# Second chunk's rounds of a tensor-product kernel as a TensorE loop of two turns, and the first output over 640 folded pairs

## The chip, the cores and the metric

The kernel runs on one core of one Trainium2 chip. TensorE (PE, with its weight loads as PEld), VectorE (DVE), ScalarE (ACT), GpSimd (POOL) and SyncE (SP) each follow their own instruction stream; semaphores order them against each other. The metric is the device time of one execution in microseconds, lower is better. The kernel before takes 154.6 us, the median of three runs from 154.34 to 154.69.

## What is computed

For each of 512 batches the input is 32 fields of 32 dimensions, `r[b, field, d]`. Two layers follow, each an outer product over fields, kept separate for each dimension, and a matrix:

```
x = inputs
for W in (W0, W1):                 # W0: 1024 x 128, W1: 4096 x 128
    z = einsum('bhd,bmd->bhmd', inputs, x).reshape(b, 32 * prev, 32)
    x = einsum('bpd,pj->bjd', z, W)
    res.append(x)
out = sum(concatenate(res, axis=1), axis=-1)    # 512 x 256
```

Because the output is summed over dimensions, the first layer's half of it needs only the Gram matrix of the fields, the sum over d of `r[u,d] r[h,d]`, times W0. That matrix is symmetric: of its 1024 entries 528 differ. The second layer's half needs the sum over d of products of three fields, the "cubes", times a table made of W0 and W1.

## The kernel before, in words

Everything is fp32, and each matmul of the source is two matmul records and two weight loads in the trace. The work has four parts.

First, tables are made of W0 and W1 (lines 587 to 618, "staged" products, copied by ScalarE at L478 and sent through HBM by SP). Second, the batches are worked through in 16 rounds ("octs") of 32 batches, eight in each of two chunks. Third, after each chunk comes its output, `output(c)`. Between the first chunk's rounds and its output stand the `natural_products`.

A round (`cubes(o)`, line 661) has three groups of matmuls. The first tile makes the cubes of near pairs: in the first chunk with full 128x128 matmuls (L645), in the second with 32 small 64x64 ones (`first_tile_squares`, L657, 64 records). The second tile (L677, L679) has 16 matmuls of 64 columns, the narrow tile (L692) eight with 48 columns of weights. The weights of these groups are products of fields made by VectorE (`products`, lines 391 to 422, buffers z1, z2 and xe by the round's parity), the moving data are the batches in `xb`, a ring of four buffers that GpSimd's DMAs fill (L335) once the round that used the buffer has ended. ScalarE copies the results from PSUM to t1, t2 and te (L493 or L501, L508, L516) and the x part of the narrow weights to xe (L485). So TensorE waits in each round for xb, z1, free t1 banks, z2, a free t2 bank, xe twice (ze_made and xe_copied) and the te bank. The program of the rounds is written out: 16 times the same, with constants in the waits.

An output accumulates the cube sum over 32 slots of t1 (L703), 16 of t2 (L707) and four of `te_slots` (L714) in the left 256 columns of the bank `acc_ps`, and then the square sum over `GRAM_SLOTS` = 8 slots of 128 Gram entries each (L717) in the right 256 columns: all 1024 pairs (u, h), with W0's rows as they are. te reaches `te_slots` and `gram` by way of HBM: SP stores te to `d_te` after the chunk's last round (L267), waits for the landing, loads the slots (L276) and then `gram` in one DMA of runs of 4 KB (L280). When the output is done, ScalarE copies the bank to `out_sb` in one piece (L523), and SP stores its two halves (L285, L286).

Nothing plans the order: each engine works through its own list, and SP's list is one queue, in which a wait holds back everything behind it.

Of the kernel before, what the change touches and what calls it, by code (L numbers as in the profile page):

```python
# [30 lines left out]
SLOTS_EACH = FIELDS // SLOT_GROUPS  # L31
GRAM_SLOTS = 8

# [13 lines left out]

def late_kernel(nc, x_dims, w0_turned, w0_rows, w1, out):
    with ExitStack() as ctx:
        def sb(name, shape, dt=F32):  # L50
            return ctx.enter_context(nc.sbuf_tensor(name, shape, dt))

        def sem(name):
            return ctx.enter_context(nc.semaphore(name))
# [9 lines left out]
        te = sb("te", [P, FIELDS, SIDE_B])  # L64
        gram = sb("gram", [P, 2, GRAM_SLOTS, SIDE_B])
        v1 = sb("v1", [P, FIELDS, J])
# [11 lines left out]
        te_slots = w0_sb[:, :, :].rearrange("p v h -> p (v h)").rearrange("p (c k b) -> p c k b", c=2, k=SLOTS_EACH)  # L78
        w_rows_sb = sb("w_rows_sb", [P, GRAM_SLOTS, J])
        w_cross = sb("w_cross", [P, FIELDS, FIELDS])  # L80
# [12 lines left out]
        te_ps = ctx.enter_context(nc.psum_tensor("te_ps", [P, 512], F32))  # L93
        acc_ps = ctx.enter_context(nc.psum_tensor("acc_ps", [P, 512], F32))
        staged_ps = [te_ps] + t1_ps + t2_ps
        natural_ps = [t1_ps[0], t1_ps[1], t2_ps[0], t1_ps[2], t1_ps[3], t2_ps[1], te_ps]
# [10 lines left out]
        w1_loaded = [sem(f"w1_loaded{k}") for k in range(PIECES)]  # L107
        w_rows_loaded = sem("w_rows_loaded")
        x_loaded = [sem(f"x_loaded{n}") for n in range(X_PARTS)]
        zeros_made = sem("zeros_made")  # L110
# [23 lines left out]
        z1_made = sem("z1_made")  # L134
        z2_made = sem("z2_made")
        t1_done = sem("t1_done")
        t2_done = sem("t2_done")
# [7 lines left out]
        t_used = sem("t_used")  # L145
        acc_done = sem("acc_done")
        acc_copied = sem("acc_copied")
        out_stored = sem("out_stored")
# [5 lines left out]
        CROSS_OPS = (1, 3, 5, 6)  # L154
        NEAR_STORES, EXTRA_STORES = 8, 4
        LATER = (CHUNK_OCTS, CHUNK_OCTS + 1)
# [4 lines left out]
        def _(sp):  # L161
# [101 lines left out]
            def store_te(c):  # L263
                sp.wait_ge(te_copied, CHUNK_OCTS * (c + 1))
                for side in range(2):
                    rows = slice(side * 64, side * 64 + X_COLS)
                    sp.dma_start(d_te[side].rearrange("e h b -> e (h b)"),  # L267
                                 te[rows, :, :].rearrange("p h b -> p (h b)")).then_inc(te_stored, 16)
                sp.wait_ge(te_stored, 32 * (c + 1))
                if c > 0:  # L270
                    sp.wait_ge(acc_done, c)
                R = FIELDS * SIDE_B
                S = X_COLS * R
                slots = bass.AP(d_te.tensor, d_te.offset + FIELDS * R,
                                [[SLOTS_EACH * SIDE_B, P], [S, 2], [1, SLOTS_EACH * SIDE_B]])
                sp.dma_start(te_slots.rearrange("p c k b -> p c (k b)"), slots)\  # L276
                    .then_inc(te_slots_loaded, 16)
                grams = bass.AP(d_te.tensor, d_te.offset,
                                [[GRAM_SLOTS * SIDE_B, P], [S, 2], [1, GRAM_SLOTS * SIDE_B]])
                sp.dma_start(gram[:, :, :, :].rearrange("p c k b -> p c (k b)"), grams).then_inc(gram_loaded, 16)  # L280

            def store_out(c):
                sp.wait_ge(acc_copied, c + 1)
                cols = slice(c * CHUNK_B, (c + 1) * CHUNK_B)
                sp.dma_start(out[J:2 * J, cols], out_sb[:, 0, :]).then_inc(out_stored, 16)  # L285
                sp.dma_start(out[0:J, cols], out_sb[:, 1, :]).then_inc(out_stored, 16)  # L286
# [21 lines left out]
            load_extra()  # L308
            sp.dma_start(w_rows_sb[:, :, :].rearrange("p k j -> p (k j)"), w0_rows).then_inc(w_rows_loaded, 16)
            for n in range(2, X_PARTS):  # L310
# [28 lines left out]
        def _(dve):  # L339
# [84 lines left out]
            def add_extra():  # L424
                dve.wait_ge(ve_loaded, 16 * 2)
                dve.tensor_tensor(ve, ve, moved_e, ALU.add).then_inc(ve_added, 1)

            def v_piece(n, flipped):
                of = (flip1 if flipped else v1) if n < NATURAL1 else (flip2 if flipped else v2)
                k = n if n < NATURAL1 else n - NATURAL1  # L430
                return of[:, k * FOUR:(k + 1) * FOUR, :].rearrange("p h j -> p (h j)")
# [27 lines left out]
            add_flipped(NATURAL1 + NATURAL2 - 1)  # L459
            add_extra()  # L460
            for o in range(CHUNK_OCTS, OCTS):
                products(o)

        @block.scalar
        def _(act):
# [85 lines left out]
        def _(pe):  # L551
# [96 lines left out]

            def first_tile_squares(o):
                banks = [first_tile_bank(2 * o + row) for row in range(2)]  # L650
                for g in range(OCT):
                    for row in range(2):
                        rows = slice(row * 64, row * 64 + 64)
                        batches = xb[o % RING][rows, 2 * row:2 * row + 2, g, :]
                        for col in range(2):
                            pairs = slice(col * 64, col * 64 + 64)
                            last = pe.matmul(banks[row][pairs, g * 64:(g + 1) * 64], z1[o % 2][rows, g, pairs], batches,  # L657
                                             start=True, stop=True, tile_position=(row * 64, col * 64))
                last.then_inc(t1_done, 2)

            def cubes(o):
                r, rb = o % 2, o % RING
                pe.wait_ge(xb_loaded[rb], 16 * GROUP_B * (o // RING + 1))
                pe.wait_ge(z1_made, Z1_OPS * (o + 1))
                if o // CHUNK_OCTS in SQUARES:
                    first_tile_squares(o)
                else:
                    first_tile(o)
                pe.wait_ge(z2_made, o + 1)
                if o >= 2:  # L670
                    pe.wait_ge(t2_copied, o - 1)
                else:
                    staged_out(t2_ps[o])
                for g in range(OCT):
# [7 lines left out]
                pe.wait_ge(ze_made, o + 1)  # L682
                pe.wait_ge(xe_copied, o + 1)
                if o >= 1:
                    pe.wait_ge(te_copied, o)
                else:
                    staged_out(te_ps)
                for i in range(QUAD):
# [7 lines left out]
            def output(c):  # L696
                pe.wait_ge(t1_copied, 2 * CHUNK_OCTS * (c + 1))
                pe.wait_ge(t2_copied, CHUNK_OCTS * (c + 1))
                cube, square = acc_ps[:, 0:CHUNK_B], acc_ps[:, CHUNK_B:2 * CHUNK_B]
                for h in range(FIELDS):  # L700
# [9 lines left out]
                if c == 0:  # L710
                    pe.wait_ge(ve_added, 1)
                    pe.wait_ge(w_rows_loaded, 16)
# [44 lines left out]
```

## Time and profile before

| | us |
|---|---|
| median of three runs | 154.6 |
| the profiled execution | 154.76 |
| its span, first to last instruction | 152.7 |
| TensorE matmul busy | 147.3 (96%) |
| TensorE weight load busy | 114.9 (75%) |
| VectorE busy | 64.3 (42%) |
| ScalarE busy | 59.7 (39%) |
| GpSimd busy | 36.1 (24%) |

The profile shows one execution. Times count from the first instruction of the span, in microseconds unless marked ns; the time of an execution is some 2 us longer than its span. Lines (L657) are lines of the kernel before. A busy TensorE is not TensorE at its peak, since matmuls overlap each other. The clock granted to TensorE is full over the whole span. In this execution the second chunk's rounds run from 97.46 to 123.33 us, and its output from there to the last copy.

### The profile page before, as it was taken

What the parts mean: (1) busy time and instruction counts of PE and PEld (TensorE: products, weight loads), DVE (VectorE), ACT (ScalarE), POOL (GpSimd) and SP (SyncE); (2) the same over time, 40 slices, a digit from 0 to 9 for tenths busy, and PEclk for the clock granted to TensorE, in tenths of its full rate; (3) what the DMA queues carried; (4) which work ended last, traced back from release to release, by engine and by line L of the source; (5) the groups of instructions that cost most, each with busy time, mean ns of one, the idle gap of its engine ahead of it and who ended that gap; (6) DMA issues with size and microseconds to landing.
All of it is one profiled execution on the core that took longest, in us unless ns stands there. A gap on an engine that the chain in (4) does not pass through costs nothing.

```text
span 152.7 us, 4010 instructions
## 1 busy us (share of the span) xinstructions
PE 147.3 (96%) x1756; PEld 114.9 (75%) x1756; DVE 64.3 (42%) x125; ACT 59.7 (39%) x109; POOL 36.1 (24%) x77
## 2 busy tenths in 40 slices
PE   6999999999999999999999999999989999999991
PEld 5742444699999998434888888898978988888880
DVE  0924900057677730799996000089997000000000
ACT  3076678666766665000100000198866730000001
POOL 8994000024444444400000000055730000000000
PEclk9999999999999999999999999999999999999999
DMA  5999999928999984999937300004110048537001
GB/s 168 340 316 336 261 233 310 302 54 340 318 283 289 345 296 100 366 307 314 416 103 267 145 4 0 0 26 122 39 39 4 4 94 210 112 129 288 0 0 69
DMA packets 17425, 28.05 MB, mean 184 GB/s; under 512 B 1984, under 2 KB 10432, under 8 KB 16960
## 3 DMA queue, kind: packets, MB, share of 16 engines
q1 hardware_dynamic: 15360, 25.69, 53.3%
q0 software_dynamic: 2048, 2.10, 5.1%
q8 instruction: 14, 0.23, 0.6%
q14 instruction: 3, 0.02, 0.0%
HBM read 17.30 MB, written 10.49 MB: 182 GB/s over the span
## 4 chain that ended last, share of the span: by engine, by line
PE 96%; issue 1%; ACT 0%; POOL 0%; POOLq 0%
PE acc_ps L703 18%; PE t_ps L645 10%; PE t_ps L677 10%; PE te_ps L692 9%; PE acc_ps L707 9%; PE t_ps L657 6%; PE acc_ps L717 5%; PE t_ps L623 4%; PE t_ps L609 4%; PE t_ps L617 4%; PE acc_ps L585 4%; PE t_ps L592 3%; PE t_ps L628 2%; PE acc_ps L714 2%; PE t_ps L679 1%; PE t_ps L600 1%
## 5 line engine op out<-in xcount | busy, mean ns | idle before, releaser
L335 POOL DMA_DIRECT2D xb<-x_dims x64 | 31.5, 500 | 75.3 <-PE te_ps L692 75.1
L703 PE MATMUL acc_ps<-t,v 128*128 128x256 f32 x128 | 28.2, 381 | 0.0
L703 PEld LDWEIGHTS acc_ps<-t,v 128*128 128x128 f32 x128 | 24.2, 190 | 4.2 <-issue 1.0
L402 DVE TENSOR_TENSOR z<-x 128x384 f32<-128x384 f32 x16 | 8.9, 557 | 43.1 <-PE t_ps L679 38.1
L415 DVE TENSOR_TENSOR z<-x 128x1024 f32<-128x1024 f32 x16 | 19.5, 1217 | 0.0
L501 ACT ACTIVATE t<-t_ps 128x512 f32<-128x512 f32 x16 | 8.7, 596 | 26.7 <-PE t_ps L657 26.7
L679 PE MATMUL t_ps<-xb,z 128*64 128x64 f32 x256 | 18.3, 225 | 0.0
L677 PE MATMUL t_ps<-xb,z 128*64 128x64 f32 x256 | 18.3, 225 | 0.0
L677 PEld LDWEIGHTS t_ps<-xb,z 128*64 128x64 f32 x256 | 16.1, 138 | 1.5
L692 PE MATMUL te_ps<-xb,xe 128*48 128x128 f32 x256 | 16.7, 273 | 0.0
L645 PE MATMUL t_ps<-xb,z 128*128 128x128 f32 x128 | 16.3, 281 | 0.0
L645 PEld LDWEIGHTS t_ps<-xb,z 128*128 128x128 f32 x128 | 15.0, 192 | 1.8 <-issue 1.8
L679 PEld LDWEIGHTS t_ps<-xb,z 128*64 128x64 f32 x256 | 16.1, 138 | 0.0
L707 PE MATMUL acc_ps<-t,v 128*128 128x256 f32 x64 | 14.1, 379 | 0.0
L692 PEld LDWEIGHTS te_ps<-xb,xe 128*48 128x48 f32 x256 | 13.5, 124 | 0.0
L707 PEld LDWEIGHTS acc_ps<-t,v 128*128 128x128 f32 x64 | 12.2, 190 | 1.6
L485 ACT ACTIVATE xe<-x 128x256 f32<-128x256 f32 x16 | 6.4, 408 | 13.0 <-DMA x<-x_dims 13.0
L516 ACT ACTIVATE te<-te_ps 128x512 f32<-128x512 f32 x16 | 9.6, 597 | 4.3 <-PE te_ps L692 4.3
L493 ACT ACTIVATE t<-t_ps 128x512 f32<-128x512 f32 x16 | 9.6, 597 | 4.2 <-PE t_ps L645 4.2
L523 ACT ACTIVATE out_sb<-acc_ps 128x512 f32<-128x512 f32 x2 | 1.2, 592 | 25.5 <-PE acc_ps L717 25.5
L508 ACT ACTIVATE t<-t_ps 128x512 f32<-128x512 f32 x16 | 9.6, 599 | 4.0 <-PE t_ps L679 4.0
L410 DVE TENSOR_TENSOR z<-x 128x512 f32<-128x512 f32 x16 | 10.9, 683 | 0.0
(63 smaller groups left out, 157.0 us busy)
## 6 DMA issues: line engine op xcount, KB each, us to landing
d_te<-te SPq DMA_DIRECT2D x4, 768.0 KB, 10.0
w_sb<-w SPq DMA_DIRECT2D x8, 256.0 KB, 5.3
xb<-x_dims POOLq DMA_DIRECT2D x64, 32.0 KB, 4.7
x<-x_dims SPq DMA_DIRECT2D x4, 512.0 KB, 8.6
v<-d_row SPq DMA_DIRECT2D x1, 2048.0 KB, 9.9
gram<-d_te SPq DMA_DIRECT2D x2, 1024.0 KB, 5.8
d_row<-te SPq DMA_DIRECT2D x4, 256.0 KB, 3.3
d_flip<-te SPq DMA_DIRECT2D x4, 256.0 KB, 3.3
```

The costliest lines, as they stand in the source:

```text
L335: pool.dma_start(xb[r][rows, b, :, :].rearrange("p g f -> p (g f)"), x_dims[rows, cols])\
L410: dve.tensor_tensor(z1[r][:, :, 64:128].rearrange("p g (n i m) -> p g n i m", n=4, i=4), eight[:, :, :, 0:4].unsqueeze(4).broadcast_to(shape),
L415: dve.tensor_tensor(z2[r][:, :, :].rearrange("p g (n i m) -> p g n i m", n=2, i=8), half[:, :, :, 0:8].unsqueeze(4).broadcast_to(shape), h ...
L493: act.activation(t1[:, :, at:at + QUAD_B], t1_ps[quad % 4][:, :].rearrange("p (b h) -> p h b", h=FIELDS), ACT.Copy).then_inc(t1_copied, 1)
L508: act.activation(target, t2_ps[o % 2][:, :].rearrange("p (c b s) -> p s c b", c=2, s=HALF), ACT.Copy)\
L516: act.activation(te[:, :, at:at + QUAD_B], te_ps[:, :].rearrange("p (b h) -> p h b", h=FIELDS), ACT.Copy).then_inc(te_copied, 1)
L645: last = pe.matmul(bank[:, :].rearrange("p (q i n) -> p q i n", q=2, i=QUAD)[:, :, i, :], z1[o % 2][:, g, :], xb[o % RING][:, :, g, :], st ...
L677: pe.matmul(batches[0:64], z2[r][:, g, 0:64], xb[rb][:, :, g, HALF:FIELDS], start=True, stop=True, tile_position=(0, 0))
L679: last = pe.matmul(batches[64:128], z2[r][:, g, 64:128], xb[rb][:, :, g, 0:HALF], start=True, stop=True, tile_position=(0, 64))
L692: last = pe.matmul(batches[:, :, i, :], xe[r][:, g, :], xb[rb][:, :, g, :], start=True, stop=True, tile_position=(0, side * 64))
L703: pe.matmul(cube, v1[:, h, :], t1[:, h, :], start=(h == 0), stop=False)
L707: last = pe.matmul(cube, v2[:, s, :], t2[:, s, :], start=False, stop=False)
```

## The change

It does two things and what follows from them.

The second chunk's eight rounds become a loop of TensorE's own program, `pe.Fori(0, 2)`, with four rounds written out in its body, one for each buffer of the `xb` ring. What a wait needs now depends on the turn, so its value is worked out from the loop's register; one increment of a new semaphore, `round_begun`, stands between a round's first three waits and its matmuls. The other engines' programs of the rounds stay as they are. The groups of matmuls move to functions of their own and do the same as before.

The square sum is taken over folded pairs. The symmetric Gram matrix is covered in blocks of eight fields: block row q is taken from column 8q on. That is 640 pairs with 5 slots in place of 1024 with 8. The host lays out W0's rows to match, twice: the row of (u, h), and the row of (h, u) or zeros within the diagonal block; VectorE adds the two once (`fold_rows`). `gram` is then loaded by eight DMAs of SP per chunk, four for each half of the batches, in runs of 1 KB and, for q = 2, of 512 bytes. With that, the second output's cube sum goes to a bank of its own (`t2_ps[0]`); its end is signalled by `cube_done`, before the gram matmuls, and the copy to `out_sb` and the stores are made in two halves, cube first.

```diff
-GRAM_SLOTS = 8
+GRAM_SLOTS = 5
...
+        cube_ps = [acc_ps, t2_ps[0]]
...
-                grams = bass.AP(d_te.tensor, d_te.offset,
-                                [[GRAM_SLOTS * SIDE_B, P], [S, 2], [1, GRAM_SLOTS * SIDE_B]])
-                sp.dma_start(gram[:, :, :, :].rearrange("p c k b -> p c (k b)"), grams).then_inc(gram_loaded, 16)
+                own = d_te[:, 0:FIELDS, :, :].rearrange("c (q m) h b -> q c m (h b)", q=BLOCKS)
+
+                def load_gram(q, side, rows, slots):
+                    width = len(slots) * SIDE_B
+                    source = own[q, side, :, q * EIGHT * SIDE_B:].rearrange("m (g n) -> m g n", n=width)
+                    target = gram[rows, side, slots.start:slots.stop, :].rearrange("p k b -> p (k b)")
+                    sp.dma_start(target, source).then_inc(gram_loaded, 16)
+
+                for side in range(2):
+                    load_gram(0, side, slice(0, 128), range(0, 2))
+                    load_gram(1, side, slice(0, 96), range(2, 4))
+                    load_gram(3, side, slice(96, 128), range(2, 4))
+                    load_gram(2, side, slice(0, 128), range(4, 5))
...
             def store_out(c):
+                cols = slice(c * CHUNK_B, (c + 1) * CHUNK_B)
+                sp.wait_ge(cube_copied, c + 1)
+                sp.dma_start(out[J:2 * J, cols], out_sb[:, 0, :]).then_inc(out_stored, 16)
                 sp.wait_ge(acc_copied, c + 1)
-                cols = slice(c * CHUNK_B, (c + 1) * CHUNK_B)
-                sp.dma_start(out[J:2 * J, cols], out_sb[:, 0, :]).then_inc(out_stored, 16)
                 sp.dma_start(out[0:J, cols], out_sb[:, 1, :]).then_inc(out_stored, 16)
...
+            def fold_rows():
+                dve.wait_ge(w_rows_loaded, 16)
+                dve.tensor_tensor(w_rows_sb[:, 0, :, :], w_rows_sb[:, 0, :, :], w_rows_sb[:, 1, :, :], ALU.add)\
+                    .then_inc(w_rows_folded, 1)
...
             def copy_acc(c):
+                if c == 0:
+                    act.wait_ge(acc_done, 1)
+                else:
+                    act.wait_ge(cube_done, c + 1)
+                    act.wait_ge(out_stored, 32 * c)
+                act.activation(out_sb[:, 0, :], cube_ps[c][:, 0:CHUNK_B], ACT.Copy).then_inc(cube_copied, 1)
                 act.wait_ge(acc_done, c + 1)
-                if c > 0:
-                    act.wait_ge(out_stored, 32 * c)
-                act.activation(out_sb[:, :, :].rearrange("p k b -> p (k b)"), acc_ps[:, :], ACT.Copy).then_inc(acc_copied, 1)
+                act.activation(out_sb[:, 1, :], acc_ps[:, CHUNK_B:], ACT.Copy).then_inc(acc_copied, 1)
...
+            def cubes_of_turn(k, turn):
+                r, o = k % 2, CHUNK_OCTS + k + RING * turn
+                pe.wait_ge(xb_loaded[k], 16 * GROUP_B * (CHUNK_OCTS // RING + turn + 1))
+                pe.wait_ge(z1_made, Z1_OPS * (o + 1))
+                pe.wait_ge(t1_copied, 2 * o - 2)
+                pe.sem_inc(round_begun, 1)
+                first_tile_squares(k)
+                pe.wait_ge(z2_made, o + 1)
+                pe.wait_ge(t2_copied, o - 1)
+                second_tile(r, k)
+                pe.wait_ge(ze_made, o + 1)
+                pe.wait_ge(xe_copied, o + 1)
+                pe.wait_ge(te_copied, o)
+                narrow_tile(r, k)
...
-                cube, square = acc_ps[:, 0:CHUNK_B], acc_ps[:, CHUNK_B:2 * CHUNK_B]
+                cube, square = cube_ps[c][:, 0:CHUNK_B], acc_ps[:, CHUNK_B:2 * CHUNK_B]
...
                 for s in range(SLOTS_EACH):
-                    pe.matmul(cube, ve[:, s, :], te_slots[:, :, s, :], start=False, stop=(s == SLOTS_EACH - 1))
-                pe.wait_ge(gram_loaded, 16 * (c + 1))
+                    last = pe.matmul(cube, ve[:, s, :], te_slots[:, :, s, :], start=False, stop=(s == SLOTS_EACH - 1))
+                last.then_inc(cube_done, 1)
+                pe.wait_ge(gram_loaded, 16 * GRAM_LOADS * (c + 1))
                 for s in range(GRAM_SLOTS):
-                    last = pe.matmul(square, w_rows_sb[:, s, :], gram[:, :, s, :],
+                    last = pe.matmul(square, w_rows_sb[:, 0, s, :], gram[:, :, s, :],
                                      start=(s == 0), stop=(s == GRAM_SLOTS - 1))
...
-            for o in range(CHUNK_OCTS, OCTS):
-                cubes(o)
+            with pe.Fori(0, CHUNK_OCTS // RING) as turn:
+                for k in range(RING):
+                    cubes_of_turn(k, turn)
             output(1)
```

## Rows read from the trace of the kernel before

**Rows 1.** The page's part 1: busy us, share of the span, instructions.

```profile
PE 147.3 (96%) x1756; PEld 114.9 (75%) x1756; DVE 64.3 (42%) x125; ACT 59.7 (39%) x109; POOL 36.1 (24%) x77
```

**Rows 2.** Table by stretch, rounds of the second chunk: length, engines' busy time, clock, DMA.

```profile
100.50:103.55 3.05, 3.05 (x117) 2.80 (x119) 2.81 (x7) 2.85 (x6) 1.97 (x4) 1.00 0.22 66
...
109.64:112.75 3.11, 3.11 (x117) 2.86 (x120) 2.81 (x7) 2.56 (x5) 1.96 (x4) 1.00 0.17 48
112.75:116.57 3.82, 3.35 (x116) 2.96 (x119) 2.79 (x6) 2.58 (x5) 0.00 (x0) 1.00 0.05 10
116.57:120.27 3.70, 3.37 (x117) 2.98 (x119) 2.04 (x4) 2.58 (x5) 0.00 (x0) 1.00 0.02 4
...
sum 25.87, PE 25.07 PEld 22.78 DVE 16.81 ACT 19.53 POOL 7.84; mean PE 3.13 PEld 2.85 DVE 2.10 ACT 2.44 POOL 0.98
```

**Rows 3.** The chain that ended last, in order of time: start, length, what.

```profile
94.00 3.45 PE acc_ps L717 x16
...
112.75 0.84 PE t_ps L657 x45
113.59 0.47 issue
...
116.57 1.07 PE t_ps L657 x59
117.64 0.33 issue
...
145.98 3.47 PE acc_ps L717 x16
149.47 0.60 ACT out_sb L523
```

**Rows 4.** The page's part 3, DMA queues: packets, MB, share of 16 engines.

```profile
q8 instruction: 14, 0.23, 0.6%
```

**Rows 5.** Three lines, 97 to 124 us, TensorE's sequencer: count, ns, first and last start.

```profile
L671 PEldq EVENT_SEMAPHORE  x8: 51/51/51, 98.1 to 120.9; - x8
...
L685 PEldq EVENT_SEMAPHORE  x8: 51/51/51, 98.9 to 121.7; - x8
...
L635 PEldq EVENT_SEMAPHORE  x14: 51/51/51, 99.4 to 119.3; - x14
```

**Rows 6.** DMA rate in 40 slices, 115.2 to 116.8 us, then 119.1 to 120.4.

```profile
GB/s 0 0 410 0 0 0 0 0 0 0 0 0 0 0 0 0 0 0 0 0 0 0 0 0 0 0 0 0 0 0 0 0 0 0 0 0 0 0 0 0
...
GB/s 0 0 504 0 0 0 0 0 0 0 0 0 0 0 0 0 0 0 0 0 0 0 0 0 0 0 0 0 0 0 0 0 0 0 0 0 0 0 0 0
```

**Rows 7.** VectorE in order of time, 85 to 124 us: start, length, what [idle before].

```profile
99.75 0.56 DVE L402 TENSOR_TENSOR z<-x 128x384 f32<-128x384 f32 x1 [17.18 <-PE t_ps L679]
...
101.03 1.22 DVE L415 TENSOR_TENSOR z<-x 128x1024 f32<-128x1024 f32 x1
```

**Rows 8.** SP's DMA issues by line: ns min/median/max, first and last start.

```profile
L209 SPq DMA_DIRECT2D d_flip<-te x4: 575/790/832, 23.0 to 27.6; - x4
...
L280 SPq DMA_DIRECT2D gram<-d_te x2: 470/471/472, 80.2 to 134.8; - x2
...
L285 SPq DMA_DIRECT2D out<-out_sb x2: 357/357/357, 102.0 to 150.1; - x2
L286 SPq DMA_DIRECT2D out<-out_sb x2: 433/433/433, 102.4 to 150.5; - x2
```

**Rows 9.** The page's part 6: DMA issues, KB each, median us to landing.

```profile
xb<-x_dims POOLq DMA_DIRECT2D x64, 32.0 KB, 4.7
...
gram<-d_te SPq DMA_DIRECT2D x2, 1024.0 KB, 5.8
```

**Rows 10.** The page's part 5, a copy of 256 columns: busy us, mean ns, idle before.

```profile
L485 ACT ACTIVATE xe<-x 128x256 f32<-128x256 f32 x16 | 6.4, 408 | 13.0 <-DMA x<-x_dims 13.0
```

**Rows 11.** Weight loads in order of time, 93 to 101 us: start, length, what.

```profile
98.48 0.13 PEld L677 LDWEIGHTS t_ps<-xb,z 128*64 128x64 f32 x1
...
100.43 0.68 PEld L657 LDWEIGHTS t_ps<-xb,z 64*64 64x64 f32 x40 [0.18 <-issue]
```

More of the change, by code:

```diff
@@ L45, with k31_kernel @@
 SQUARES = (1,)
-def late_kernel(nc, x_dims, w0_turned, w0_rows, w1, out):
+def k31_kernel(nc, x_dims, w0_turned, w0_rows, w1, out):
     with ExitStack() as ctx:
@@ L64, in late_kernel @@
         te = sb("te", [P, FIELDS, SIDE_B])
-        gram = sb("gram", [P, 2, GRAM_SLOTS, SIDE_B])
+        gram = sb("gram", [P, 2, GRAM_SLOTS + 3, SIDE_B])
         v1 = sb("v1", [P, FIELDS, J])
@@ L78, in late_kernel @@
         te_slots = w0_sb[:, :, :].rearrange("p v h -> p (v h)").rearrange("p (c k b) -> p c k b", c=2, k=SLOTS_EACH)
-        w_rows_sb = sb("w_rows_sb", [P, GRAM_SLOTS, J])
+        w_rows_sb = sb("w_rows_sb", [P, 2, GRAM_SLOTS, J])
         w_cross = sb("w_cross", [P, FIELDS, FIELDS])
@@ L108, in late_kernel @@
         w_rows_loaded = sem("w_rows_loaded")
+        w_rows_folded = sem("w_rows_folded")
         x_loaded = [sem(f"x_loaded{n}") for n in range(X_PARTS)]
@@ L135, in late_kernel @@
         z2_made = sem("z2_made")
+        round_begun = sem("round_begun")
         t1_done = sem("t1_done")
@@ L146, in late_kernel @@
         acc_done = sem("acc_done")
+        cube_done = sem("cube_done")
+        cube_copied = sem("cube_copied")
         acc_copied = sem("acc_copied")
@@ L154, in late_kernel @@
         CROSS_OPS = (1, 3, 5, 6)
-        NEAR_STORES, EXTRA_STORES = 8, 4
+        NEAR_STORES, EXTRA_STORES, GRAM_LOADS = 8, 4, 8
         LATER = (CHUNK_OCTS, CHUNK_OCTS + 1)
@@ L308, in _ @@
             load_extra()
-            sp.dma_start(w_rows_sb[:, :, :].rearrange("p k j -> p (k j)"), w0_rows).then_inc(w_rows_loaded, 16)
+            sp.dma_start(w_rows_sb[:, :, :, :].rearrange("p n k j -> p (n k j)"), w0_rows).then_inc(w_rows_loaded, 16)
             for n in range(2, X_PARTS):
@@ L460, in _ @@
             add_extra()
+            fold_rows()
             for o in range(CHUNK_OCTS, OCTS):
@@ L647, in first_tile @@
                     last.then_inc(t1_done, 1)
[L649 to L659, printed above, removed]
             def cubes(o):
@@ L664, in cubes @@
                 pe.wait_ge(z1_made, Z1_OPS * (o + 1))
[L665 to L668, printed above, removed]
+                first_tile(o)
                 pe.wait_ge(z2_made, o + 1)
@@ L673, in cubes, with first_tile_squares, second_tile @@
                     staged_out(t2_ps[o])
+                second_tile(r, rb)
+                pe.wait_ge(ze_made, o + 1)
+                pe.wait_ge(xe_copied, o + 1)
+                if o >= 1:
+                    pe.wait_ge(te_copied, o)
+                else:
+                    staged_out(te_ps)
+                narrow_tile(r, rb)
+            def cubes_of_turn(k, turn):
[8 more added lines that the diff above has]
+                second_tile(r, k)
+                pe.wait_ge(ze_made, o + 1)
+                pe.wait_ge(xe_copied, o + 1)
+                pe.wait_ge(te_copied, o)
+                narrow_tile(r, k)
+            def first_tile_squares(k):
+                banks = [t1_ps[(2 * k + row) % 4] for row in range(2)]
+                for g in range(OCT):
+                    for row in range(2):
+                        rows = slice(row * 64, row * 64 + 64)
+                        batches = xb[k][rows, 2 * row:2 * row + 2, g, :]
+                        for col in range(2):
+                            pairs = slice(col * 64, col * 64 + 64)
+                            last = pe.matmul(banks[row][pairs, g * 64:(g + 1) * 64], z1[k % 2][rows, g, pairs], batches,
+                                             start=True, stop=True, tile_position=(row * 64, col * 64))
+                last.then_inc(t1_done, 2)
+            def second_tile(r, rb):
                 for g in range(OCT):
@@ L681, in cubes, with narrow_tile @@
                 last.then_inc(t2_done, 1)
[L682 to L687, printed above, removed]
+            def narrow_tile(r, rb):
                 for i in range(QUAD):
@@ L711, in output @@
                     pe.wait_ge(ve_added, 1)
-                    pe.wait_ge(w_rows_loaded, 16)
+                    pe.wait_ge(w_rows_folded, 1)
                 for s in range(SLOTS_EACH):
-                    pe.matmul(cube, ve[:, s, :], te_slots[:, :, s, :], start=False, stop=(s == SLOTS_EACH - 1))
-                pe.wait_ge(gram_loaded, 16 * (c + 1))
+                    last = pe.matmul(cube, ve[:, s, :], te_slots[:, :, s, :], start=False, stop=(s == SLOTS_EACH - 1))
+                last.then_inc(cube_done, 1)
+                pe.wait_ge(gram_loaded, 16 * GRAM_LOADS * (c + 1))
                 for s in range(GRAM_SLOTS):
-                    last = pe.matmul(square, w_rows_sb[:, s, :], gram[:, :, s, :],
+                    last = pe.matmul(square, w_rows_sb[:, 0, s, :], gram[:, :, s, :],
                                      start=(s == 0), stop=(s == GRAM_SLOTS - 1))
@@ L742 @@
     w0 = np.asarray(L0_rec_W0)
+    table = w0.reshape(FIELDS, FIELDS, J)
+    rows = np.zeros((2, P, GRAM_SLOTS, J), np.float32)
+    for q, first, slots in ((0, 0, (0, 1)), (1, 0, (2, 3)), (3, 96, (2, 3)), (2, 0, (4,))):
+        for m in range(EIGHT):
+            for k in range(FIELDS - q * EIGHT):
+                u, h = q * EIGHT + m, q * EIGHT + k
+                p, slot = divmod(m * (FIELDS - q * EIGHT) + k, len(slots))
+                rows[0, first + p, slots[slot]] = table[u, h]
+                if k >= EIGHT:
+                    rows[1, first + p, slots[slot]] = table[h, u]
     arrays = {
@@ L745 @@
         "w0_turned": w0.T,
-        "w0_rows": w0.reshape(P, GRAM_SLOTS * J),
+        "w0_rows": rows.transpose(1, 0, 2, 3).reshape(P, 2 * GRAM_SLOTS * J),
         "w1": np.asarray(L0_rec_W1).reshape(FIELDS, P, J).transpose(1, 0, 2),
@@ L753 @@
     out = nc.dram_tensor("out", (2 * J, BATCH), F32, kind="ExternalOutput").ap()
-    late_kernel(nc, *args, out)
+    k31_kernel(nc, *args, out)
     result = run_bass_kernel_spmd(nc, [arrays], core_ids=[0])
```

## The prediction

> **What bounds the kernel now.** I read four views. First the page: TensorE (PE) has work for 147.3 of 152.7 us, 96% [rows 1], and no other engine for half of them. So a microsecond counts where it is taken from TensorE's own row, or after its last matmul; work of another engine counts only where TensorE comes to wait for it. Then the table by stretch, one stretch for each of the eight rounds of the second chunk [rows 2]: undisturbed rounds last 3.045 us, the fifth 3.11, the sixth 3.82, the seventh 3.70. The eight together last 25.87 us; eight at 3.045 would be 24.36, so 1.51 us are lost here, and VectorE and ScalarE are busy for at most 2.9 us in a round. Third, the chain in order of time [rows 3]: in the sixth and seventh round TensorE stops within the 64 small matmuls of the first tile, after 45 and after 59 of them, for 0.47 and 0.33 us, and the reason is "issue": no semaphore holds it.
>
> Fourth, the instruction packets. Queue 8 moved 14 packets, 0.23 MB [rows 4], 16.4 KB each. TensorE has 3512 matmul and weight-load records [rows 1] and a few of its sequencer in each round (30 in these eight [rows 5]), so a packet is some 250 instructions. Between the two stops lie 19 + 32 + 16 + 59 = 126 matmuls with their weight loads, 252 instructions, and some four sequencer rows: one packet of 256. The stops are places where the next block of program had not come. The packets start at 115.28 and 119.17 us [rows 6], 3.9 us apart, and the stops end at 114.06 and 117.98, 3.92 apart. So a block takes 3.9 us when the engine waits for it, and only one is on its way at a time. A round is 224 instructions and some four sequencer rows, 228 in 3.045 us; 256 take 3.42. The program is used up faster than it comes, by 0.5 us in each block; the first four rounds live on what came during the slow output matmuls.
>
> **The change part by part.** The profiled execution took 154.76 us (span 152.7); the median of the runs shown is 154.6, 0.16 less. I count against 154.76.
>
> *Fewer slots of the first output.* Each output has 8 slots at two matmul records, 16 records in 3.45 and 3.47 us [rows 3]. Five slots take 10/16: 2.16 and 2.17. Both stretches stand on the chain: -1.29 and -1.30 us.
>
> *The folding of the weight rows* is one VectorE addition, 128x640. Nearest rows: VectorE is idle for 17.18 us before the second chunk's third round [rows 7]; 1024 columns took it 1.22 us in the same group, so 640 take some 0.8 (an estimate in proportion), and vanish there. Without that cover they would cost 0.8.
>
> *Eight gram loads in place of one.* Behind the one load of before nothing waits but the slots' matmuls, and on SP the output's stores. One issue took 0.47 us and started at 134.8 [rows 8]; it landed 5.8 us later [rows 9]. Eight at 0.47 with gaps of 0.04 start the last at 138.4; landed at 144.2. They are needed at 145.98. The slack is 1.8 us, and it moves with the rounds, since the chain of stores starts from the last round. Upper end: an issue of 0.83 us, the longest of a like row [rows 8], puts the last at 140.9 and lands it at 146.7: 0.7 late. By the diff the bytes shrink from 1024 to 640 KB, so a landing over 5.8 us isn't likely, although the runs become 1 KB and 512 B. I take 0, by the nearest row, the gram load itself. In the first output the load started at 80.2, so even the upper end is there by 93. The Trainium skill, on its page "DMA: Bandwidth & Descriptors", under "Rules for kernel authors", advises to join many small transfers into a large one, which speaks against this edit; the slack above is what it would have to eat.
>
> *The cube sum in its own bank, copied early.* Today one copy of 512 columns follows the last matmul (0.60 us [rows 3]), then two stores, 0.36 us of issue for the first and 0.04 of gap before the second [rows 8]. Afterwards the cube half is copied and stored while the gram matmuls run (2.2 us of cover, against 0.41 + 0.36). Behind the last matmul remain a copy of 256 columns, 0.41 by the nearest row [rows 10], and one store. Off the end: 0.19 + 0.40 = 0.59 us. Ends: 0.2 if the single store lands no sooner, 0.7. The first output's copy becomes two as well, 0.82 for 0.59 on ScalarE, in the second round, where it has 0.2 us free [rows 2] and each of its copies is due a round later.
>
> *The loop.* It is worth at most the 1.51 us. The body has four rounds; with about nine sequencer instructions more in each (eight waits, an increment, and arithmetic for their values, less the four of now) a round is some 237 and the body 950 instructions, under four blocks. The first turn must fetch them as today. The first four rounds lost nothing today, the fifth 0.06; with 4% more instructions the shortage comes a little sooner, and I leave 0.3 us in the first turn (ends 0 and 0.9, the size of one stop and its refill). The second turn runs over the same blocks. If they are still there it loses nothing: -1.2 us (-0.6 to -1.5). No backward branch of TensorE is in this trace, so this is the step with least behind it. From below: an instruction that its sequencer handles alone, 51 ns [rows 5], hidden by the lead below. From above: a full block wait, 3.9 us. I take the lower, because all a stop shows is a block that had never been loaded. The Trainium skill, on "Runtime: NRT & Kernel Launch" under "Instruction fetch mechanics", gives TensorE room for 2048 instructions, refilled in blocks of 256, and by that the body stays; the same section warns that a taken branch out of a window of two blocks forces a fetch before execution goes on, and by that it would not. By the first the sum is the one below, by the second it is rival 1's. The trace agrees with the blocks of 256 and shows no branch.
>
> When these stops go, what is late next? Not VectorE or ScalarE: the second round holds 3.05 us with 2.81 and 2.85 us of their work in it [rows 2]. Not the x loads: after a round's end POOL issues four in 2 us [rows 2], landing 4.7 us after issue [rows 9], and three rounds, 9.1 us, pass until their use.
>
> *Waits for register values.* A wait holds back every later instruction of TensorE, and ScalarE's copies and VectorE's products wait for those; its values are worked out by the sequencer. Today its waits take 51 ns each [rows 5] and hide because it runs ahead: the wait for the second tile was handled at 98.1 while that tile's first weights loaded at 98.48 [rows 11], and the wait for the next round at 99.4 with that round's weights at 100.43. So the lead is some 0.4 us ahead of the second tile and 1.0 at a round's end. With one or two arithmetic instructions each, two waits before the second tile make four to six instructions, 0.2 to 0.3 us: just hidden. A round's end has three waits, an increment and the branch: ten instructions, 0.5: hidden. I take 0. Below zero nothing is to be had here, since the four of today are hidden too. The upper end: all 15 to 25 of a round on the path, 0.8 to 1.3 us a round, is excluded by a lead that exists; at twice 51 ns each, 0.2 us would show before the second tile and up to 0.4 before the narrow one (three waits, a lead between the two above): 5 us in eight rounds at most.
>
> Sum: 1.29 + 1.30 + 0.59 + 1.2 = 4.38; 154.76 - 4.38 = 150.4, and 150.2 from the median. I say **150.3 us**.
>
> **The rivals.**
> 1. *The second turn fetches again, with a stop at the branch* (other side). The branch goes to a block that is gone: 3.9 us less the lead of 1.0, 2.9 lost at one place. With no lead left, three crossings of the second turn lose 0.6 each (3.9 less 256/237 of 3.045), 1.8, and the first turn 0.3: 5.0 in place of 1.51. 154.76 - 3.18 + 3.5 = 155.1. It decides the sign once the loop loses more than 3.2 us. For it: fetching is one block ahead, which looks like a small store. Against it: nothing in the trace drops a block. The two-block rule that the Trainium skill states (above) is this mechanism.
> 2. *The loop doesn't do what it says*: blocks are fetched again, but ahead of time, also at the branch. Stops stay as they are: 154.76 - 3.18 = 151.6.
> 3. *The sequencer becomes the bound*: register waits use up the lead. At 0.2 us a round, 1.6: 152.0; at 0.6 a round 155.2. For: the margin before the second tile is 0.1 us. Against: the lead of 1 us at the round's end, and four waits a round that cost nothing today.
> 4. *Late gram loads*, 0.7: 151.1.
>
> **How the numbers follow.** Forecast 0.56; rival 1 0.14; rival 2 0.10; rival 3 0.14 (most of it between 151.2 and 153); rival 4 0.06. The forecast alone spans 149.6 to 151.2: 0.7 at most in the tail and the first turn either way. To hold 8 in 10, the range takes in rivals 2 and 4 and most of 3: **149.6 to 153.2**; rival 1 stays out. Faster by over 0.2% (0.3 us, what a measurement of this kernel can tell from no change), so below 154.3: 0.56 + 0.10 + 0.06 + 0.11 of rival 3 + 0.01 of rival 1 = 0.84. Slower, above 154.9: 0.11. Between: 0.05.
>
> **What would show it.** Right: the gram matmuls come 10 and 10 and last 2.16 us each; rounds five to eight of the second chunk last 3.05 us and have no "issue"; queue 8 moves 10 or 11 packets in place of 14 [rows 4], none of them in the second turn; the last copy is 256 columns wide with one store behind it. Wrong: a stop at the seam between fourth and fifth round (rival 1), packets at the same 3.9 us through the second turn (2), a gap at the same place in each round, before the second or the narrow tile (3), a wait of the gram matmuls on a DMA (4). A gain under 2 us would mean that the loop costs what the slots give.

## The result, and the profile after

The changed kernel takes 149.22 us (median of four runs, 148.88 to 149.94), the kernel before 154.64; the ratio is 0.965, with a 95% interval from 0.960 to 0.970. The forecast was 150.3 us with a range from 149.6 to 153.2: the direction is as forecast, the gain is 5.4 us where the sum had 4.4, and the time lies 0.4 us under the range. Three later runs of the kernel before lie over 1.5% above the fastest of their series, count as slow, and are left out of the spreads and means given below.

The profiled execution of the changed kernel took 149.07 us. From its page, the parts that answer to [rows 1] and [rows 4]:

```profile
span 147.3 us, 4018 instructions
...
PE 143.4 (97%) x1744; PEld 111.7 (76%) x1744; DVE 65.2 (44%) x126; ACT 59.9 (41%) x111; POOL 36.4 (25%) x77
...
q8 instruction: 10, 0.16, 0.5%
```

TensorE has twelve matmul records fewer (six in each output), and its program came in 10 packets instead of 14. Its chain in order of time, start and length, as [rows 3]:

```profile
1.31 4.61 PE acc_ps L611 x12
...
28.58 1.78 PE t_ps L671 x16
...
93.17 2.16 PE acc_ps L762 x10
...
104.46 1.32 PE t_ps L717 x61
...
142.57 2.17 PE acc_ps L762 x10
144.76 0.38 ACT out_sb L549
```

The Gram matmuls are down from 3.45 and 3.47 us to 2.16 and 2.17, as worked out. After the last matmul comes a copy of 0.38 us instead of 0.60. The first two lines hold what the prediction did not look at. In the kernel before they read:

```profile
1.31 5.45 PE acc_ps L585 x12
...
29.42 1.78 PE t_ps L645 x16
```

The warm-up, twelve matmul records of one shape ahead of the first product that the change does not touch, took 5.45 us there and 4.61 here, and the first round begins 0.84 us earlier for it. Next the second chunk's rounds, as [rows 2]:

```profile
95.32:98.37 3.05, 3.05 (x117) 2.80 (x119) 0.76 (x3) 1.58 (x3) 0.00 (x0) 1.00 0.03 5
...
104.46:107.74 3.28, 3.28 (x117) 2.98 (x119) 2.84 (x7) 2.58 (x5) 1.96 (x4) 1.00 0.20 49
107.74:110.78 3.04, 3.04 (x116) 2.79 (x118) 2.80 (x7) 2.56 (x5) 1.96 (x4) 1.00 0.16 38
...
116.88:119.92 3.04, 3.04 (x113) 2.79 (x113) 0.00 (x0) 2.26 (x4) 0.00 (x0) 1.00 0.00 0
sum 24.60, PE 24.60 PEld 22.53 DVE 16.87 ACT 19.57 POOL 7.85; mean PE 3.08 PEld 2.82 DVE 2.11 ACT 2.45 POOL 0.98
```

The first turn has one short loss, 0.23 us in its last round; the second turn, from 107.74, has none, and no stop stands at the seam between the two. The DMA queues of the two turns say why. First turn (95.32 to 107.74 us):

```profile
q0 software_dynamic: 371, 0.39, 11.9%
q1 hardware_dynamic: 288, 0.26, 6.1%
q8 instruction: 3, 0.05, 1.9%
q14 instruction: 1, 0.01, 0.3%
```

Second turn (107.74 to 119.92 us), where this one queue moved anything:

```profile
q0 software_dynamic: 141, 0.14, 4.5%
```

Three blocks of TensorE's program in the first turn, none in the second. (The packet of q14 is half the size of those of [rows 4]; the page of the kernel before has such packets too, and whose program they carry the view does not say.)

The pair of profiles adds up in this way. Start 0.84; first output 1.29; rounds 25.87 - 24.60 = 1.27; second output 1.30; behind the last matmul 154.76 - 149.45 = 5.31 before and 149.07 - 144.74 = 4.33 after, 0.98. Together 5.68, and the two executions differ by 5.69.

### The profile page after: what moved, and what is told of

Same layout as the page of the kernel before. It is cut to its first block, busy times and chain, and to the rows that moved or that the text cites. A ratio compares the mean times of both kernels' runs of the same rounds, so it can differ in the third digit from the quotient of the medians.

```text
span 147.3 us, 4018 instructions
## 1 busy us (share of the span) xinstructions
PE 143.4 (97%) x1744; PEld 111.7 (76%) x1744; DVE 65.2 (44%) x126; ACT 59.9 (41%) x111; POOL 36.4 (25%) x77
## 3 DMA queue, kind: packets, MB, share of 16 engines
q0 software_dynamic: 2048, 2.10, 5.2%
## 4 chain that ended last, share of the span: by engine, by line
PE 97%; POOL 0%; ACT 0%; issue 0%; POOLq 0%
PE t_ps L671 11%; PE t_ps L725 11%; PE acc_ps L747 10%; PE t_ps L747 10%; PE te_ps L736 9%; PE t_ps L717 6%; PE t_ps L751 5%; PE acc_ps L751 5%; PE t_ps L649 4%; PE t_ps L635 4%; PE t_ps L643 4%; PE t_ps L618 3%; PE acc_ps L611 3%; PE acc_ps L762 3%; PE t_ps L654 2%; PE t_ps L626 1%
## 5 line engine op out<-in xcount | busy, mean ns | idle before, releaser
L747 PE MATMUL acc_ps<-t,v 128*128 128x256 f32 x64 | 14.1, 381 | 0.0
L747 PE MATMUL t_ps<-t,v 128*128 128x256 f32 x64 | 14.1, 381 | 0.0
L747 PEld LDWEIGHTS acc_ps<-t,v 128*128 128x128 f32 x64 | 12.1, 190 | 2.4 <-issue 0.8
L747 PEld LDWEIGHTS t_ps<-t,v 128*128 128x128 f32 x64 | 12.1, 190 | 1.8 <-issue 0.2
L460 DVE TENSOR_TENSOR v<-t_ps,v 128x512 f32<-128x512 f32 x11 | 7.5, 686 | 7.1 <-PE t_ps L649 7.0
```

The lines of the kernel that those rows point to most:

```text
L747: pe.matmul(cube, v1[:, h, :], t1[:, h, :], start=(h == 0), stop=False)
```

## The experiments

Three theories stood against each other for the part that the sum lacked. A: the warm-up's length is chance, the same for both kernels. B: the change, its loop above all, makes TensorE's clock rise earlier. D: the stops of the kernel before vary between executions, so that a profile with few of them understates what the loop removes. Where a text on record speaks of the clock's rise, it is the moment at which the trace's own record of the granted clock begins, at 1.00 (2.4 GHz): 6.60 us in the profile of the kernel before, 4.90 in that of the changed one. For the time ahead of it the trace holds no value, and the tables print 1.00 there as well; that the clock is full is shown from that moment on, not over the whole span.

### The parts alone

The change without the loop, the same calls written out with constants:

```diff
-            with pe.Fori(0, CHUNK_OCTS // RING) as turn:
+            for turn in range(CHUNK_OCTS // RING):
                 for k in range(RING):
                     cubes_of_turn(k, turn)
...
-                pe.sem_inc(round_begun, 1)
```

> The change without the loop: five slots, eight gram loads, the cube sum in its own bank, and the second chunk's rounds written out with constant waits. If the terms add: 1.29 + 1.30 + 0.69 = 3.28 us less than before, 1.27 more than the changed kernel, with stops of the kind 'issue' in rounds five to seven and 14 instruction packets. If the loop did more than remove those stops (or the eight loads cost something that it hides), the difference to the changed kernel is not 1.27 but further from it by over 0.5.

And the kernel before with the loop alone:

```diff
-            for o in range(CHUNK_OCTS, OCTS):
-                cubes(o)
+            with pe.Fori(0, CHUNK_OCTS // RING) as turn:
+                for k in range(RING):
+                    cubes_of_turn(k, turn)
```

> The kernel before with the loop alone: eight slots, one gram load, one copy of the output. If the terms add: 1.27 us less than before, second chunk's rounds 24.6 us together, 10 instruction packets, output as before (3.45 us of gram matmuls each, a copy of 512 columns). If the loop's gain hangs on the shorter output ahead of it, the first turn has more stops and the rounds last 25.0 or more.

On the same chip stood the two kernels unchanged:

> The kernel before, unchanged, for another sample of the moment at which TensorE's clock rises. In the profile of before it rose at 6.60 us and the twelve warm-up matmul records took 5.45 us; in the profile of the change it rose at 4.90 us and they took 4.61. Theory A (the moment is chance, the same for both kernels): the warm-up group takes anything between about 4.5 and 5.5 us here, and the runs of one kernel differ by up to 0.9 us from each other. Theory B (the change moved the moment): 5.4 to 5.5 us again, and runs within 0.3 us.

> The changed kernel, unchanged. Theory A: warm-up group between 4.5 and 5.5 us, runs spread by up to 0.9 us, and over many runs a mean gain of 4.55 us over the kernel before (1.29 + 1.30 + 1.27 + 0.69, as the two profiles differ after the warm-up). Theory B: 4.6 us again and a mean gain of 5.4.

Medians: before 154.67 us (153.84 to 155.25), unchanged copy of it 154.78 (ratio 1.001, 0.998 to 1.004), loop alone 153.19 (0.991, 0.988 to 0.995), slots and tail alone 150.57 (0.976, 0.970 to 0.981), both 149.26 (0.969, 0.964 to 0.974). The product of the two parts is 0.967: they add up within the intervals. The kernel without the loop still has a stop, in its chain:

```profile
111.33 0.97 PE t_ps L716 x54
112.30 0.60 issue
```

and its program still comes in 14 packets, by its page:

```profile
q8 instruction: 14, 0.23, 0.6%
```

In the kernel with the loop alone the eight rounds, as one stretch of the table (columns as in [rows 2]), are

```profile
97.03:121.69 24.66, 24.64 (x897) 22.48 (x897) 16.84 (x30) 19.50 (x38) 7.84 (x16) 1.00 0.12 34
```

and 10 packets carry its program, as in the full change. 24.66 us with the longer output ahead of it, against 24.60 in the full change: the loop's gain does not hang on the folded slots. In microseconds the loop alone gave 1.5 in the median, and 1.3 on top of the other part (150.57 to 149.26), where 1.27 was expected. The other part gave 4.1 where 3.28 was expected. Its profile (150.65 us, 4.11 under that of the kernel before) shows where the rest lies. Its eight rounds, with the program written out as before, are

```profile
96.10:121.42 25.32, 24.71 (x897) 22.55 (x897) 16.83 (x30) 19.59 (x39) 7.84 (x16) 1.00 0.12 35
```

or 0.55 us less than in [rows 2], by one stop instead of two; behind the last matmul come 4.43 us, 0.90 less than before where the expectation had 0.69, and the start gives 0.07. So the stops moved with no loop to remove them. Runs of the kernel before lie up to 2.1 us apart on one chip (154.18 to 156.30 in 17 runs).

### A longer warm-up with a gate

To free the comparison from the warm-up, both kernels got a longer one and a gate ahead of the first product ("pinned" below): in the first pair 18 warm-up matmuls and a wait for the last piece of W1, in the second pair, shown here, 30 and a wait for the second part of the input:

```diff
-WARM = 6
+WARM = 30
...
                 pe.wait_ge(w_cross_cleared, BLOCKS)
+                pe.wait_ge(x_loaded[1], 16)
```

> The kernel before with 18 warm-up matmuls in place of 6 and with the first real product held until the last piece of W1 has landed (some 12 us): the first real matmul no longer depends on when the clock rises. Its own time means little (several us more than before); it is one half of a pair. Both theories: the runs of it lie closer together than those of the kernel before (2.7 us from lowest to highest over 19 runs) if the rising clock makes that spread, and as far apart if something else does.

> The changed kernel with the same two edits, the other half of the pair. What the change does after the start, by the profiles: 1.30 + 1.30 for the slots, 1.23 for the rounds, 0.73 behind the last matmul within the span and 0.26 outside of it, 4.8 us. Theory A (the 0.84 us of the warm-up in the profiled pair was chance) and theory B (the change moves the clock's rise) both expect 4.8 here; a difference of 5.4, as between the medians of the unpinned kernels (154.67 and 149.24), would mean that the rest comes from neither, but from a place behind the start.

> A later pin, since in the first pair the warm-up ended at 10.9 and 12.2 us, by the clock and not by the load. Now 30 warm-up matmuls, over at 14.7 us with an early rise of the clock and at 16.9 with a late one, and the first product held until the second part of the input has landed (some 16.8 us). If the rising clock makes the spread of the kernel before (standard deviation 0.65 us over 36 runs), it is 0.3 or less here; if the spread stays at 0.6, it comes from elsewhere.

> The changed kernel with the same pin. If all of the difference behind the start is what the profiles show (slots, rounds, tail, 4.8 us), the pair differs by 4.8, and what the unpinned kernels differ by beyond it (5.4 in the mean) belongs to the start. If the pair differs by 5.4 as well, a part of the gain lies behind the start and I have not found it.

First pair: medians 160.07 and 155.30 us, but the profiles show that the gate did not do its work: the first product follows right on the warm-up, at 12.23 and 10.94 us. Second pair: 165.59 (165.33 to 166.25) and 161.13 (160.62 to 161.24). There too the first product follows on the warm-up, at 17.15 and 16.62 us, so the start is not taken out, and 0.5 us of the profiled pair still lies in it. The means differ by 4.7 us in either pair; how much of that is the start's these pairs do not show. Nor do they show its share of the spread: the standard deviation of the kernel before is 0.35 us with the second pin and 0.38 without it on the same chip, that of the changed kernel 0.24 over five runs. Besides, 24 more matmuls ahead move the rounds against the blocks of program, and both kernels have other stops now. The chain of the kernel before with this pin:

```profile
115.92 0.76 issue
...
120.35 0.51 issue
```

and of the changed kernel with it:

```profile
114.21 0.31 issue
...
118.34 0.49 issue
```

The changed kernel stops here in its first turn: its third and fourth round last 3.68 and 3.84 us, 1.4 us lost where it lost 0.23 unpinned; its second turn again loses nothing (3.05 us in each of its four rounds). The eight rounds take 26.79 us in the kernel before and 25.80 in the changed one, so the loop gives 1.0 here. That the first turn's price hangs on where the blocks' borders fall is argued.

### Fewer warm-up matmuls

```diff
-WARM = 6
+WARM = 4
```

> The changed kernel with 4 warm-up matmuls in place of 6. Eight records at half clock end near 4.7 us, so the first products start at some 5.1 us, when W1's first piece is there. If the clock rises late (6.6 us), 0.8 us less than the changed kernel, since the half-speed time is spent on real work; if it rises early (4.9), no difference, because W1's last piece lands near 12 us and holds the products. Theory A: about 0.4 us less on average, 148.8; theory B: no difference, 149.2.

> The kernel before with 4 warm-up matmuls in place of 6; the changed kernel with 4 takes 148.9 in the mean. If the rest of the difference (0.6) belongs to the time at which the clock rises, it goes away where the start no longer hangs on it: 148.9 + 4.8 = 153.7, a gain of 1.1 on the kernel before. If it lies behind the start: 154.4, a gain of 0.45 as for the changed kernel.

The changed kernel with four: 148.87 us (148.71 to 149.28) where the kernel before ran at 155.01. The kernel before with four: 154.62 on a chip where it takes 155.44 with six; ratio 0.995, 0.992 to 0.997. That is 0.8 less, between the two amounts expected, and its profile shows why it settles little: its rounds lasted 26.97 us in that execution, the slowest of the ten. That was the first sign for theory D.

### More profiles of both

> The kernel before, a further profile. Between the unpinned kernels the mean gain is 5.4 us, between the profiles' own parts behind the start 4.8, and of the pinned pairs 4.7. Theory A (chance of the start): over more profiles the first round of the first chunk begins between 28.4 and 29.5 us in both kernels alike, and the second chunk's rounds of this kernel last 25.6 to 25.9. Theory D (the stops of this kernel vary, and the two profiles so far had few): rounds up to 27 us, mean at 26.2, while the start is the same.

> As the one before it: theory A a first round between 28.4 and 29.5 and rounds of 25.6 to 25.9; theory D rounds of 25.6 to 27. Theory B (the loop moves the clock's rise): the rise at 6.4 us or later each time, the first round at 29.2 or later.

> The changed kernel, a further profile. Theory A: the first round begins between 28.4 and 29.5; theory B: the clock rises by 5.4 us again and the first round begins by 28.7; theory D: the second chunk's rounds last 24.4 to 24.6 each time, whatever the start.

> As the one before it: theory A a first round anywhere between 28.4 and 29.5; theory B by 28.7; theory D rounds of 24.4 to 24.6.

The times are 155.04, 154.75, 150.26 and 149.22 us. The first of the two of the kernel before, by stretch:

```profile
105.94:109.25 3.31, 3.31 (x116) 2.97 (x119) 2.84 (x7) 2.57 (x5) 1.96 (x4) 1.00 0.19 50
109.25:112.75 3.50, 3.27 (x117) 2.88 (x118) 2.80 (x7) 2.56 (x5) 1.96 (x4) 1.00 0.14 43
112.75:116.58 3.83, 3.36 (x117) 2.98 (x119) 2.79 (x7) 2.58 (x5) 0.00 (x0) 1.00 0.03 5
...
sum 26.81, PE 25.75 PEld 23.11 DVE 16.84 ACT 19.57 POOL 7.85; mean PE 3.22 PEld 2.89 DVE 2.10 ACT 2.45 POOL 0.98
```

The same kernel as in [rows 2], and 0.94 us more in the same eight rounds: here the fourth, fifth and eighth round stop as well. Over its four profiles the rounds last 25.87, 25.60, 26.81 and 25.73 us, 26.0 in the mean; over five of the changed kernel 24.60, 24.37, 24.37, 24.60 and 24.51, 24.5. So the loop is worth 1.5 us in the mean, and theory D holds for 0.24 us of what the profiled pair lacked.

And its start, by the chain:

```profile
1.31 4.79 PE acc_ps L585 x12
...
28.76 1.78 PE t_ps L645 x16
```

A warm-up of 4.79 us without a loop: theory B, an early rise with the loop and a late one without, falls in the form in which it stood. It falls from the other side as well, in a later profile of the changed kernel (`after_pair`, below):

```profile
1.31 5.49 PE acc_ps L611 x12
...
29.53 1.78 PE t_ps L671 x16
```

The third profile of the changed kernel has a short warm-up and yet starts late, since W1 was late for the second product:

```profile
2.12 6.55 DMA w_sb<-w
...
8.80 4.53 PE t_ps L618 x10
...
29.98 1.78 PE t_ps L671 x16
```

The first round begins at 29.42, 29.54, 28.76 and 29.55 us in four profiles of the kernel before and at 28.58, 28.79, 29.98, 28.70 and 29.53 in five of the changed one: means 29.32 and 29.12, ranges that overlap. Of the 0.84 us of the profiled pair 0.2 remains, and nine profiles do not tell 0.2 from nothing. A weaker form of B stays open: with six warm-up matmuls, the record of the granted clock begins before 5.4 us in five of the seven profiles of kernels with the loop and in one of the five without it, too few to tell odds from chance.

### The tail

```diff
                 sp.wait_ge(cube_copied, c + 1)
+                sp.wait_ge(acc_copied, c + 1)
                 sp.dma_start(out[J:2 * J, cols], out_sb[:, 0, :]).then_inc(out_stored, 16)
-                sp.wait_ge(acc_copied, c + 1)
```

> The changed kernel with the first store of the output held until the second half is copied too, so that both stores stand behind the last matmul again; the copies stay in two halves. If the tail's gain is the store taken off the end: 0.34 us of issue and its gap of 0.06 more within the span, 0.4, and the time beyond the span back from 1.80 to 2.04 us if that hangs on how many stores are under way at the end: 0.65 in all. If the early store is worth nothing (the landing of the last one decides): no difference.

> The changed kernel on the same chip as the two beside it: 149.2 to 149.4 in the mean, 5.4 less than the kernel before.

> The changed kernel with 4 warm-up matmuls, beside the one with 6 on one chip. If half-speed time at the start is the price: 0.3 to 0.5 less, and a smaller spread, since the first products start at 5.1 us whatever the clock does. If the last piece of W1 holds the products in any case: no difference.

Medians, in this order, 149.83, 149.60 and 149.28 us; before 154.70. SP in order of time in the run with late stores:

```profile
146.39 0.34 SPq L301 DMA_DIRECT2D out<-out_sb  x1
146.77 0.43 SPq L302 DMA_DIRECT2D out<-out_sb  x1
```

and in the changed kernel:

```profile
131.44 5.51 SPq L289 DMA_DIRECT2D gram<-d_te  x8
143.01 0.34 SPq L300 DMA_DIRECT2D out<-out_sb  x1
145.17 0.34 SPq L302 DMA_DIRECT2D out<-out_sb  x1
```

With late stores the last matmul ends at 145.90 and the execution at 150.80, 4.90 us behind it, against 4.33: the early store is worth 0.57 us, 0.4 by the start of the last issue and the rest, most of it, because that issue lasts 0.43 instead of 0.34. The time beyond the span stayed at 1.80 us, so it does not hang on when the first store goes out. The runs (means 149.96 and 149.55, standard deviations 0.53 and 0.42, six each) agree with 0.57 but do not tell it from nothing; it rests on the profiles, where the tail of the changed kernel is 4.33 to 4.37 us in all five.

Four warm-up matmuls in place of six: 0.26 us less in the mean (149.29 against 149.55), 0.3 in the median, with a standard deviation of 0.29 instead of 0.42. The expected amount was 0.3 to 0.5. Six runs each do not separate them; the direction fits the start's share, and it is the fastest version run here.

## Why the prediction missed

*The slots* (2.59 us) came as worked out, 1.29 and 1.30. *The folding of the rows* (0.82 us at 76.2, shortly before VectorE is idle for 15) and *the eight gram loads* cost nothing, but the loads were not as cheap to issue as the nearest row had it: 5.51 us for eight where the prediction had 4.1, half way to its upper end of 0.83 each. They landed faster than it had: the last issue starts at 136.4 us, and by 138.8 the transfers were over, 2.5 us later where the prediction had 5.8. The matmuls started at 142.57 without a wait, so rival 4 falls.

*The loop's mechanism* is as described: one block of some 256 instructions comes ahead, and the second turn runs over blocks that are still there. Rival 1 falls, by the seam without a stop and the second turn without a packet; rival 2 by the same packets. *The waits for register values* are hidden, and cheaper than thought: where the prediction counted nine sequencer instructions more in a round, the trace has some five rows a round in place of four, and seven for the loop as a whole. Two of the waits ahead of a round (L697 for z1, L698 for free t1 banks) show one row each, a register operation, with no row of a wait beside it. L702 is the wait for the t2 bank, L775 the loop itself (count, ns min/median/max, first and last start):

```profile
L697 PEldq FUSED_REGOPS  x8: 37/40/51, 91.5 to 115.7; - x8
...
L698 PEldq FUSED_REGOPS  x8: 37/37/51, 91.6 to 115.8; - x8
...
L702 PEldq EVENT_SEMAPHORE  x6: 51/51/51, 99.0 to 117.5; - x6
L702 PEldq ALU_OP  x2: 36/39/42, 96.0 to 108.4; - x2
...
L775 PEldq ALU_OP  x2: 32/32/32, 106.6 to 118.8; - x2
L775 PEldq COMPARE_BRANCH  x2: 76/160/243, 106.7 to 118.9; - x2
```

Rival 3 falls with them; the rounds last 3.05 us.

What failed are sizes of three terms, and with them the lower end of the range.

1. *The loop, 1.2 us.* The working took the 1.51 us of stops from one profile as the most to be had and left 0.3 in the first turn. The profiled pair gave 1.27. But the same kernel loses 1.2 to 2.4 us in these rounds from one execution to the next, 1.6 in the mean over four, and the first turn keeps 0 to 0.23 (1.4 in the second pinned pair). The term is 1.5 in the mean.
2. *The tail, 0.59 us*, with an upper end of 0.7. It is 0.98: the early store 0.57 instead of 0.40, the shorter copy 0.22 instead of 0.19, and some 0.2 in the time beyond the span that the working did not look at (2.04 to 2.06 us in all profiles with the old tail, 1.79 to 1.83 in those of the change, 1.88 without the loop), whose cause is open.
3. *The start* was not in the sum at all, though the profile has it at its head, with matmul records of very unlike length in one group of the same shape (below). It made 0.84 us of the profiled pair, by chance as far as is known, and 0.2 in the mean.

With the three as measured the sum is 2.59 + 1.5 + 0.98 + 0.2 = 5.3, from 154.64 to 149.4, and the runs have 149.2 to 149.6. The range allowed 0.7 us below the forecast "in the tail and the first turn"; it left out what executions vary by, and runs of the kernel before alone lie up to 2.1 us apart.

The Trainium skill's two rules on "Runtime: NRT & Kernel Launch", "Instruction fetch mechanics", part here. The room of 2048 instructions for TensorE agrees with the trace as far as this body goes: four rounds of 224 matmul and weight-load instructions and a few of the sequencer, some 3.6 blocks, are run again without a packet. The warning of a window of two blocks does not hold for it.

## What to carry to other kernels

Where the engine that sets the end stops for "issue" with no semaphore behind it, count the instructions between two stops and compare the distance with the packets of the instruction queue: equal distances point to the program itself as the late transfer, and here a loop whose body stayed loaded removed the stops of its second turn. Look at such a stop in several executions before pricing it, since the same kernel lost 1.2 us in one and 2.4 in another. And go through the head and the tail of the span line by line, as parts of the sum: here they held 0.6 us that the sum did not have.

## What the runs showed of the hardware

- TensorE's program came in blocks of some 256 instructions, one at a time; in the kernel before the packets of the second chunk's rounds started 3.65 to 3.97 us apart, while 256 instructions of small matmuls are used up in 3.4 (from rounds of 3.045 us with 228).
- A backward branch that was taken cost its sequencer 243 ns, the one not taken 76, both hidden behind work already queued.
- The same twelve warm-up records lasted from 4.61 to 5.49 us in profiles of the same kernel. By shape (ns min/median/max), in the changed kernel's first profile:

```profile
L611 PE MATMUL acc_ps<-out_sb x12: 379/631/792, 1.3 to 5.5; 128*128 128x256 f32 x12
```

  From the second on they start 0.43 us apart up to 4.89 us and 0.22 apart from then on, and 4.90 us is where the trace's record of the granted clock begins, at 2.4 GHz. The two go together in the other profiles: with the loop alone the record begins at 4.29 us and the warm-up lasts 4.31, with the slots and tail alone 6.47 and 5.39, in the kernel before 6.60 and 5.45; a microsecond later costs 0.49. That the clock stood at 1.2 GHz ahead of that moment is worked out from the doubled distance; the trace holds no value there. Why the moment differs between executions was not tied to anything that the edits changed.
- Why the time beyond the span differs between 1.80 and 2.05 us with the kernel stays open: the late stores did not bring it back, and the kernel with the loop alone has 2.04.
